# Thirty matmuls on the identity added to the TensorE order of the last three graphs

### What does this kernel compute?

```
h = relu(layernorm(x))
for 3 layers:                       # gated graph network
    m    = h @ weight[l]
    aggr = A^T @ m                  # A = (adj != 0)
    h    = gru(aggr, h)             # gates r, z, candidate n; three 128x128 matrices on each side
x = x + h
h = relu(layernorm(x))
v = h @ W^T                         # graph attention
e = leaky(v@a1 [i] + v@a2 [j]);  att = softmax over j where adj > 0
x = x + att @ v
```

### What was edited?

A new function `idle(i, s, n)` waits for `hnb_done` to reach the count of GRU steps ahead of step (i, s), and then issues n matmuls of the identity by itself into the first 128 columns of bank HN. Nobody reads what they write: the next product into HN starts afresh. It is called five times in the TensorE order, in four places of the tail (the second and third calls stand on either side of one step), with 6, 14, 5, 3 and 2 matmuls. No instruction of another engine, no DMA and no other order changes.

```diff
+            def idle(i, s, n):
+
+                pe.wait_ge(hnb_done, before(i, s))
+                for _ in range(n):
+                    pe.matmul(HN[:, 0:P], ident[:], ident[:], start=True, stop=True)
+
...
             neighbour_terms(17, 1)
             turn_state(16, 0, 2)
+            idle(17, 2, 6)
             from_state(17, 1, 2, HN)
             turn_result(17, 1)
             from_state(17, 1, 2, R)
...
             neighbour_terms(18, 2)
+            idle(18, 0, 14)
             turn_normed(18, 2)
+            idle(18, 0, 5)
             project(18, 2)
+            idle(18, 0, 3)
             neighbour_terms(19, 3)
+            idle(18, 0, 2)
             turn_prob(18, 2, 0)
             turn_prob(18, 2, 1)
             attend(18, 2, 0)
```

### What does the profiler show before the change?

The page is one execution under the profiler, slowest core; times in us unless marked ns, Lnnn a source line. Parts: engine busy times, 40 slices in busy tenths (PEclk is TensorE's granted clock), DMA queues, the critical chain, the costliest instruction groups (busy, mean ns, idle before and its releaser), DMA issues.

```text
span 477.4 us, 8140 instructions
## 1 busy us (share of the span) xinstructions
PE 456.3 (96%) x2584; PEld 385.0 (81%) x2584; DVE 426.7 (89%) x1085; ACT 355.5 (74%) x640; POOL 141.7 (30%) x169
## 2 busy tenths in 40 slices
PE   8799999999999999999999999999999999989586
PEld 7577787788888888888888888888888888867485
DVE  4878998999999999999999999999999998987743
ACT  3457667778978797878978797878978797867364
POOL 3122453242324223241424124232423223223200
PEclk9989999999999999999999999999999999998859
DMA  8400020201202030201202030200203000000001
GB/s 327 175 1 0 9 103 2 110 2 51 84 23 110 24 110 24 86 26 37 97 23 111 22 112 22 91 23 24 109 22 112 22 2 24 0 24 0 24 1 45
DMA packets 7242, 26.41 MB, mean 55 GB/s; under 512 B 800, under 2 KB 800, under 8 KB 5152
## 3 DMA queue, kind: packets, MB, share of 16 engines
q1 hardware_dynamic: 7200, 25.90, 14.9%
HBM read 21.70 MB, written 4.19 MB: 54 GB/s over the span
## 4 chain that ended last, share of the span: by engine, by line
PE 87%; DVE 6%; ACT 4%; issue 2%; POOL 1%; DMA 1%; DVEq 0%; SPq 0%
PE X L1181 18%; PE G L1297 12%; PE G L1286 6%; PE R L1165 5%; PE R L1166 4%; PE R L1167 4%; PE Z L1167 4%; PE Z L1165 4%; PE Z L1166 4%; PE X L1231 3%; PE G L1264 2%; PE HN L1165 2%; PE HN L1167 2%; PE HN L1166 2%; PE IN L1167 2%; PE IN L1165 2%
## 5 line engine op out<-in xcount | busy, mean ns | idle before, releaser
L1181 PE MATMUL X<-A_ring,nat_hi 128*128 128x512 f32 x192 | 79.3, 413 | 1.0 <-DVE nat_lo L747 1.0
L1181 PE MATMUL X<-A_ring,nat_lo 128*128 128x512 f32 x192 | 76.1, 397 | 0.0
L1297 PE MATMUL G<-hp,probT 128*128 128x128 f32 x512 | 67.0, 280 | 0.7 <-DVE out_sb L864 0.7
L1297 PEld LDWEIGHTS G<-hp,probT 128*128 128x128 f32 x512 | 64.0, 196 | 2.2 <-issue 0.9
L852 DVE SCALAR_TENSOR_TENSOR prob<-e 128x512 f32<-128x512 f32 x64 | 49.1, 767 | 12.4 <-ACT e L444 11.1
L382 ACT CAST agg_hi<-X 128x512 fp32r<-128x512 f32 x48 | 28.2, 587 | 35.9 <-PE X L1181 35.8
L262 POOL TENSOR_TENSOR hT_lo<-hT,hT_hi 128x512 fp32r<-128x512 f32 x19 | 24.5, 1290 | 92.1 <-ACT hT_hi L370 72.3
L402 ACT ACTIVATE tr<-R,bias 128x512 f32<-128x512 f32 x48 | 33.4, 695 | 24.6 <-PE R L1167 24.6
L443 ACT ACTIVATE e<-g,nb 128x512 f32<-128x512 f32 x64 | 46.4, 724 | 6.7 <-DVE nb L845 6.7
L1181 PEld LDWEIGHTS X<-A_ring,nat_hi 128*128 128x128 f32 x192 | 36.7, 191 | 11.2 <-DVE nat_lo L747 3.1
L444 ACT ACTIVATE e<-g,nb 128x512 f32<-128x512 f32 x64 | 45.7, 714 | 0.0
(11 more groups left out here) (125 smaller groups left out, 1201.6 us busy)
## 6 DMA issues: line engine op xcount, KB each, us to landing
adj_raw<-in_adj SPq DMA_DIRECT2D x16, 1024.0 KB, 4.9
x_ring<-in_x SPq DMA_DIRECT2D x16, 256.0 KB, 2.7
out_x<-out_sb SPq DMA_DIRECT2D x16, 256.0 KB, 2.0
inner_in<-in_inner SPq DMA_DIRECT2D x1, 384.0 KB, 6.1
outer_in<-in_outer SPq DMA_DIRECT2D x1, 325.0 KB, 5.5
```

What stands on the lines that cost most here:

```text
L1181: mm = pe.matmul(X[:], part[s][:, c], A_ring[:, (k - s) % RING, c], start=(c == 0 and part is nat_hi), stop=(c == C - 1 and part is nat_lo))
L1297: mm = pe.matmul(G2[:, c * D:(c + 1) * D], probT[:, c % 2, j], hp[:, (k + 1) % 2, j, 0:D], start=(j == 0), stop=(j == C - 1))
```

### What were the times without the change?

| | us |
|---|---|
| median of three runs | 479.29 |
| lowest, highest | 477.17, 480.46 |
| the profiled execution's own time | 480.37 |
| its span, first to last instruction | 477.4 |
| TensorE matmul busy in the span | 456.3 (96%) |
| DVE busy in the span | 426.7 (89%) |
| ACT busy in the span | 355.5 (74%) |
| mean granted clock | 0.979 |

### What was expected?

TensorE, busy 96%, was taken as the body's bound; the tail's chain runs over PE, then between PE, ACT and DVE. 480.37 - 1.3 - 3.0 = 476.1, less half of 1.08: 475.5 us, within 474.0 to 477.0 (chance 0.60).

### Did it help?

The kernel now needs 0.87% less time.

The changed kernel takes **474.58 us** (median of five, 474.28 to 475.13) against 479.18 us before (five runs, 477.17 to 480.46): ratio 0.9913, 95% interval 0.9885 to 0.9941. That is 0.9% faster; 475.5 us, or 0.8%, was forecast. The five runs also lie closer together, within 0.85 us instead of 3.3.

A forecast was written before the change was run, and what follows sets the result against it.

The forecast's parts named there:

- A: Tail stretch from 426.40 us: TensorE stands in waits, then runs at half rate from 430.30 to 433.60; six matmuls fill it.
- B: Later tail stretch: TensorE issues nothing from 447.97 to 451.08 us and has half rate from 450.80 to 464.30.
- rival 3: ACT or DVE are late next sooner than worked out: half of the gain, about 478 us; chance 0.08.
- Rival 1: The six matmuls make no difference at A and only B gains: 476.9 us; chance 0.10.
- The rule about pauses: It warns only of pauses well longer than A's; by it the six matmuls there would buy nothing.
- The fit: The 6 matmuls at A and the 14 at B end 0.2 us before the real work waiting on POOL starts.
- A's term: Full rate at A saves 1.3 us carried through to 444 us; bounds 0.8 and 1.6.
- B's steps: Savings through B: copy at 458.27 1.3 us, at 460.12 1.8, `nb` 0.9, at 464.90 3.0; bounds 1.8 and 3.4.
- The correction to the median: Profiled execution is 1.08 us over the median; half is taken off, from 476.1 to 475.5 us.
- Rival 2: Clock falls again past 456 us, B's work being much transposes: 1.4 gained instead of 3.0, 477.2 us; chance 0.12.
- Rival 4: Added matmuls run at half rate: 5, 3 and 2 cost 1.7 us, 482.1; with overruns 485.7; chance 0.10.
- The last call's 0.44 us: The 2 matmuls ahead of the first chunk's `turn_prob` have no cover: 0.44 us onto PE's part of the chain.

The follow-up runs named there:

- the run of A alone: Changed kernel with only the 6 matmuls at A, the other four calls removed: 476.95 us, ratio 0.9956 to the kernel before.

### Why was the prediction right, and where it was not?

- *The mechanism* was right: the clock stays up through A and B, ACT and DVE hold back no more of it than was worked out (rival 3), and A and B add up. Rival 1 (A not helped) is ruled out by the run of A alone. The rule about pauses, in "TensorE: Matmul & The Clock Gate" of the Trainium skill, section "Why this matters for your kernels", read as the prediction reads it, would have left A at full rate before the change; the run of A alone, with A 1.50 us shorter, disagrees with it, as did the row.
- *The fit* was right to a tenth: 0.2 us to spare was forecast at A and at B, 0.19 was measured at both.
- *A's term* was a little small, 1.3 against 1.50. I bounded it by ACT's idle in front of one copy; by `neighbour_terms(18)` more of PE's saving had come through.
- *B's steps* came out nearly as worked: 1.37 against 1.3, 1.83 against 1.8, `nb` moved by 0.94 against 0.9, and the last, 3.19 against 3.0, because I gave the two exponentials ahead of the fourth copy 461.9 - 460.5 = 1.4 us, where the chain after has 0.62 + 0.61 for them. Both terms together, 4.3 forecast, were 4.7.
- *The correction to the median* was too small, and its reason was wrong. I took off half of 1.08 us for a clock that falls elsewhere in other runs. In fact nearly all of the 1.08 lay outside the span: the profiled execution of before had 2.97 us around its span, where of 31 further executions of that kernel 30 have 1.76 to 2.59 and one has 3.07 (middle 1.94); the changed kernel's profiled one has 474.28 - 472.5 = 1.78. Its span of 477.4 was an ordinary one among theirs (middle 477.1). The right sum sets the span's gain against the median: with the 4.3 that I had worked out, 479.29 - 4.3 = 475.0. So the forecast's 475.5 lies 0.9 us above the 474.58 measured for two reasons of like size, terms that were 0.4 too small and a correction that was 0.5 too small.
- *The spread.* That runs differ in where the clock falls was right: of the 31, those with a mean clock of 0.982 have spans of 474.6 to 475.4 us, those with 0.975 have 477.6 to 478.6. The 0.85 us within which the five runs of the change lie is partly luck: the same fills as transposes spread over 1.86 us (473.13 to 474.99), since the start still falls, for a longer or a shorter time.
- *Rival 2* leaned on transposes counting for less, which "TensorE: Matmul & The Clock Gate" of the Trainium skill, section "Part 4: PE-mode transpose", also says. Both runs with transposes disagree: 474.27 us with fills made of them, and a pace that doubles with nothing but them on PE. So the transposes in B are no reason for its half rate before. What was missing was work between the waits: ten matmuls put there brought the clock back in 3.4 us. That ten transposes would have done it there too is likely, but was not run by itself.
- *Rival 4's price* was too high. Its 1.7 us for the 5, 3 and 2 at half rate took for granted that they don't mend the clock; without the 14 they did so in 3.4 us. An overrun does cost time, as it said, but it charged it in full: twice the 14 costs 1.9 us for an overrun of 2.9, because ACT comes late to that point too.
- *The last call's 0.44 us* on PE's part of the chain was right as a place and wrong as a price: without it the first copy comes 0.45 us sooner and nothing is won at the end.

### What carries over to other kernels?

Where the profile shows TensorE's clock at 0.50 in stretches with waits of a few microseconds, fill the waits with matmuls or transposes that nobody reads, just long enough to end before what the engine waits for; an overrun is paid for as soon as the next engine's own slack is used up. Fill the smaller gaps behind the longest one as well, since here they decided how long the clock stayed down, and judge a fill by several executions, because the same program falls in some and not in others. Set a forecast against the span, and see first whether the time around the span is an ordinary one.

### What did the runs show of the hardware that was not expected?

Transposes hold and raise TensorE's clock as matmuls do: 16 records in 3 us, then 30 in 3 us, with transposes alone. In the first microseconds the granted-clock column reads 1.00 even where the pace is that of half rate: 21 records in 4 us, then 20 in 2 us, both at 1.00. The clock's fall does not follow from the program alone: two profiles of one kernel, with PE busy for 2.0 of 4.4 and 2.1 of 4.5 us ahead, went on at 0.50 and at 1.00.
